# Row numbers of a product-key lookup picked from shells, half by wide instructions and half by fused ones

### What does this kernel compute?

```python
scores, idx = jax.lax.top_k(sim, PK_TOPK)              # 16 of 64, in both halves
idx0 = idx[0]
idx1 = idx[1] * NUM_KEYS
index = (idx0[..., :, None] + idx1[..., None, :]).reshape(b, n, HEADS, PK_TOPK * PK_TOPK)
score = (scores[0][..., :, None] + scores[1][..., None, :]).reshape(b, n, HEADS, PK_TOPK * PK_TOPK)
final_scores, pk_idx = jax.lax.top_k(score, FINAL_TOPK)
final_indices = jnp.take_along_axis(index, pk_idx, axis=-1)
final_scores = jax.nn.softmax(final_scores, axis=-1)
...
k = jnp.einsum('bnhk,bnhkd->bnhd', kv_scores, keys_table[ind])
v = jnp.einsum('bnhk,bnhkd->bnhd', kv_scores, values_table[ind])
```

### What does the change do?

The row numbers of the pairs leave the tile of the sums (`pairs` keeps the sums alone) and go to `pair_rows`, for the 7 gathered heads only, in another order of cells: first the 8 cells that can hold the best four, then the 12 more that can hold places five to eight, then the other 30. `cell_no` holds each position's number in the old order. The first eight places are picked by six wide instructions: compare, multiply and add up over 7 heads x 4 places x 8 cells, then over 7 x 4 x 20. Only the last eight places have the fused instruction, 56 a tile, over all 50 cells, now in 7 pieces. The pairs take 7 + 14 instructions instead of 7; `front` keeps 32 pieces, the last five empty instead of two. 28 small copies at the start lay out `cell_no`.

```diff
+SHELLS = (((0, 1, 0, 4), (1, 1, 0, 2), (2, 2, 0, 1)),
+          ((0, 1, 4, 4), (1, 1, 2, 2), (2, 2, 1, 1), (4, 4, 0, 1)),
+          ((0, 1, 8, 8), (1, 1, 4, 4), (2, 1, 2, 3), (3, 1, 2, 2), (4, 1, 1, 2), (5, 3, 1, 1), (8, 8, 0, 1)))
+NEAR = (8, 20, NC)
...
-FRONT_STEPS = 256
-FRONT_REST = 2
+FRONT_STEPS = 220
+FRONT_REST = 5
...
-OH_PIECES = 11
+OH_PIECES = 7
...
-        onehot = sims[:, 0:HG * TOPK * NC].rearrange("p (h k c) -> p h k c", h=HG, k=TOPK)
+        onehot = sims[:, 0:HG * 8 * NC].rearrange("p (h k c) -> p h k c", h=HG, k=8)
+        near = [sims[:, HG * 8 * NC + NG * 4 * at:HG * 8 * NC + NG * 4 * (at + n)].rearrange("p (h k c) -> p h k c", h=NG, k=4) for at, n in ((0, NEAR[0]), (NEAR[0], NEAR[1]))]
...
-        pairs = sb("pairs", [TILE, 2, HV, NC])
+        pairs = sb("pairs", [TILE, HV, NC])
+        pair_rows = sb("pair_rows", [TILE, NG, NC])
...
+                            nc.vector.tensor_copy(cell_no[:, at:at + n], iota[:, first:first + n]).then_inc(setup, 1)
...
-                        out = pr[:, :, at:at + rn * n].rearrange("p g (r n) -> p g r n", r=rn)
-                        own.step(nc.vector.tensor_tensor(out, f0[:, :, r0:r0 + rn].unsqueeze(3).to_broadcast([TILE, R, rn, n]),
-                                                         f1[:, :, 0:n].unsqueeze(2).to_broadcast([TILE, R, rn, n]), ALU.add))
+                        own.step(nc.vector.tensor_tensor(pairs[:, :, at:at + rn * n].rearrange("p g (r n) -> p g r n", r=rn),
+                                                         half[0][:, 0, :, r0:r0 + rn].unsqueeze(3).to_broadcast([TILE, HV, rn, n]),
+                                                         half[1][:, 0, :, 0:n].unsqueeze(2).to_broadcast([TILE, HV, rn, n]), ALU.add))
...
+                    at = 0
+                    for shell in SHELLS:
+                        for r0, rn, c0, n in shell:
+                            own.step(nc.vector.tensor_tensor(pair_rows[:, :, at:at + rn * n].rearrange("p g (r n) -> p g r n", r=rn),
+                                                             half[0][:, 1, ND:HV, r0:r0 + rn].unsqueeze(3).to_broadcast([TILE, NG, rn, n]),
+                                                             half[1][:, 1, ND:HV, c0:c0 + n].unsqueeze(2).to_broadcast([TILE, NG, rn, n]), ALU.add))
+                            at += rn * n
                     yield
...
+                    for q in range(2):
+                        n, ks = NEAR[q], slice(4 * q, 4 * q + 4)
+                        shape = [TILE, NG, 4, n]
+                        one = near[q]
+                        own.step(nc.vector.tensor_tensor(one, cell_no[:, 0:n].unsqueeze(1).unsqueeze(1).to_broadcast(shape), placef[:, :, ks].unsqueeze(3).to_broadcast(shape), ALU.is_equal))
+                        own.wait()
+                        own.step(nc.vector.tensor_tensor(one, one, pair_rows[:, :, 0:n].unsqueeze(2).to_broadcast(shape), ALU.mult))
+                        own.wait()
+                        own.step(nc.vector.tensor_reduce(rowf[:, :, ks], one, AX.X, ALU.add))
+                    yield
+                    own.wait()
                     for piece in range(OH_PIECES):
-                        for j in range(piece * NG * TOPK // OH_PIECES, (piece + 1) * NG * TOPK // OH_PIECES):
-                            hh, kk = divmod(j, TOPK)
-                            own.step(nc.vector.scalar_tensor_tensor(out=onehot[:, hh % HG, kk, :], in0=iota[:], scalar=placef[:, hh, kk:kk + 1], in1=pairs[:, 1, ND + hh, :],
-                                                                    op0=ALU.is_equal, op1=ALU.mult, accum_out=rowf[:, hh, kk:kk + 1]))
+                        for j in range(piece * NG * 8 // OH_PIECES, (piece + 1) * NG * 8 // OH_PIECES):
+                            hh, kk = divmod(j, 8)
+                            own.step(nc.vector.scalar_tensor_tensor(out=onehot[:, hh % HG, kk, :], in0=cell_no[:], scalar=placef[:, hh, 8 + kk:9 + kk], in1=pair_rows[:, hh, :],
+                                                                    op0=ALU.is_equal, op1=ALU.mult, accum_out=rowf[:, hh, 8 + kk:9 + kk]))
                         yield
                         own.wait()
```

More of the change, by code:

```diff
@@ L276, in tower @@
         iota = sb("iota", [TILE, NC])
+        cell_no = sb("cell_no", [TILE, NC])
         wk = sb("wk", [D, R * NK])
@@ L370, in tower @@
         bstep = sem("b_vector_step")
-        SETUP = 15
+        SETUP = 43
         consts_in, setup = sem("a_consts_in"), sem("a_setup")
@@ L1127, in _ @@
                 nc.vector.tensor_copy(ident_b[:], k["ident"][:]).then_inc(setup, 1)
+                at = 0
+                for shell in SHELLS:
+                    for r0, rn, c0, n in shell:
+                        for r in range(r0, r0 + rn):
+                            first = sum(CUTS[0:r]) + c0
+                            nc.vector.tensor_copy(cell_no[:, at:at + n], iota[:, first:first + n]).then_inc(setup, 1)
+                            at += n
                 nc.vector.tensor_copy(keys_k[:, 0:NC, :], iota[:].unsqueeze(2).to_broadcast([TILE, NC, TOPK])).then_inc(setup, 1)
@@ L1368, in front @@
                     own.wait()
-                    f0 = half[0][:].rearrange("p a h k -> p (a h) k")
-                    f1 = half[1][:].rearrange("p a h k -> p (a h) k")
-                    pr = pairs[:].rearrange("p a h k -> p (a h) k")
                     at = r0 = 0
@@ L1384, in front @@
                     for hh in range(HV):
-                        own.step(nc.vector.max(best[:, hh, 0:8], pairs[:, 0, hh, :]))
+                        own.step(nc.vector.max(best[:, hh, 0:8], pairs[:, hh, :]))
                     yield
@@ L1388, in front @@
                     for hh in range(ND, HV):
-                        own.step(nc.vector.max_index(place[:, hh - ND, 0:8], best[:, hh, 0:8], pairs[:, 0, hh, :]))
+                        own.step(nc.vector.max_index(place[:, hh - ND, 0:8], best[:, hh, 0:8], pairs[:, hh, :]))
                     yield
                     for hh in range(HV):
-                        own.step(nc.vector.match_replace(pairs2[:, hh, :], best[:, hh, 0:8], pairs[:, 0, hh, :], LOWEST))
+                        own.step(nc.vector.match_replace(pairs2[:, hh, :], best[:, hh, 0:8], pairs[:, hh, :], LOWEST))
                     yield
```

### What does the profiler show before the change?

One profiled execution on the slowest core, in us unless ns is written; L12 is line 12 of the kernel. 1 busy time (PEld: TensorE's weight loads), 2 busy tenths in 40 slices (PEclk: granted clock), 3 DMA queues, 4 the chain that ended last, 5 costly groups with the idle time before them and its releaser, 6 DMA issues.

```text
span 14992.6 us, 258243 instructions
## 1 busy us (share of the span) xinstructions
PE 11727.3 (78%) x63618; PEld 9951.4 (66%) x63618; DVE 9777.2 (65%) x56119; ACT 8048.7 (54%) x24870; POOL 10610.1 (71%) x11093
## 2 busy tenths in 40 slices
PE   6777878788888888788888877888888888888544
PEld 5666666667667667666766766666676666676433
DVE  4766666666666666666666666676666666666652
ACT  2555555555555555555555555555555555555432
POOL 1777777777777777777777777777777777777774
PEclk6666666666666656666666666666666666666555
DMA  1222222222222222222222222222222222222221
GB/s 36 76 74 80 80 73 78 79 74 77 78 78 72 79 75 76 79 77 72 79 78 72 81 79 79 73 77 78 74 78 77 74 80 77 73 78 78 78 74 48
DMA packets 599400, 1122.75 MB, mean 75 GB/s; under 512 B 279137, under 2 KB 284595, under 8 KB 597654
## 3 DMA queue, kind: packets, MB, share of 16 engines
q0 software_dynamic: 354816, 727.37, 18.8%
q1 hardware_dynamic: 242966, 377.42, 8.0%
HBM read 1042.37 MB, written 63.72 MB: 74 GB/s over the span
## 4 chain that ended last, share of the span: by engine, by line
PE 37%; DVE 26%; ACT 17%; issue 11%; POOL 8%; DMA 0%; SPq 0%; ACTq 0%; DVEq 0%; POOLq 0%
ACT GW L1024 8%; POOL G L1104 8%; DVE kv_sum L1469 4%; DVE sims L1412 3%; PE ps L552 3%; PE ps_a L753 3%; PE ps L544 3%; PE ps L655 3%; DVE ranks L1350 2%; PE ps_d L765 2%; PE ps L646 2%; ACT P_hid L916 2%; PE ps_d L724 2%; PE ps L599 2%; PE ps L626 2%
## 5 line engine op out<-in xcount | busy, mean ns | idle before, releaser
L1104 POOL DMA_INDIRECT G<-in_table,rows_at x11088 | 10609.8, 957 | 4214.4 <-issue 3308.0
L1024 ACT ACTIVATE GW<-G,weight 128x128 f32<-128x128 f32 x11088 | 3647.9, 491 | 573.7 <-DMA G<-in_table,rows_at 394.9
L1412 DVE SCALAR_TENSOR_TENSOR sims<-iota,placef,pairs 128x50 f32<-128x50 f32 x11088 | 2223.3, 266 | 2.0
L1452 DVE SCALAR_TENSOR_TENSOR E<-ps_d,E 128x256 f32<-128x256 f32 x1584 | 666.2, 421 | 2190.5 <-ACT E L1004 2176.7
L753 PE MATMUL ps_a<-T,E 128*128 128x128 f32 x6336 | 1619.9, 402 | 233.6 <-DVE E L1452 229.6
L1469 DVE TENSOR_REDUCE kv_sum<-GW 128x128 f32<-128x2048 f32 x693 | 1577.0, 2276 | 334.4 <-ACT GW L1024 334.4
L753 PEld LDWEIGHTS ps_a<-T,E 128*128 128x128 f32 x6336 | 1306.3, 287 | 480.7 <-issue 470.8
L765 PE MATMUL ps_d<-sT,c_pick 128*128 128x128 f32 x6336 | 1486.1, 381 | 15.5 <-ACT sims L987 15.5
L765 PEld LDWEIGHTS ps_d<-sT,c_pick 128*128 128x128 f32 x6336 | 1325.2, 290 | 62.6 <-issue 62.6
L916 ACT ACTIVATE P_hid<-ps,nb,rq 99x99 f32<-99x99 f32 (+1 forms) x2048 | 948.3, 476 | 711.1 <-DVE nb L1215 702.4
L599 PE MATMUL ps<-v,PT 99*99 99x64 f32 x6144 | 830.8, 292 | 230.3 <-DVE O L1224 228.6
(11 more groups left out here) (219 smaller groups left out, 22657.1 us busy)
## 6 DMA issues: line engine op xcount, KB each, us to landing
T<-dense_rows SPq DMA_DIRECT2D x792, 256.0 KB
G<-in_table,rows_at POOLq DMA_INDIRECT x11088
kv_rows<-kv_sum SPq DMA_DIRECT2D x99, 512.0 KB
r_kv<-kv_rows SPq DMA_DIRECT2D x64, 792.0 KB
pix<-in_pixT SPq DMA_DIRECT2D x66, 594.0 KB, 4.4
xb<-xn_rows SPq DMA_DIRECT2D x99, 32.0 KB
r_h<-h_rows SPq DMA_DIRECT2D x64, 49.5 KB
r_x<-xn_rows SPq DMA_DIRECT2D x64, 49.5 KB
```

The costliest lines, as they stand in the source:

```text
L1024: ins = nc.scalar.activation(scaled_rows[:, :, j], rows[:, j * 2 * D:(j + 1) * 2 * D], ACT.Copy, scale=weight[b][:, g, j:j + 1])
L1104: pool.indirect_dma_start(G[(b * NG + g) % SLOTS][:, j * 128:(j + 1) * 128], None, c["table"], bass.IndirectOffsetOnAxis(ap=rows_at[b][:, ...
L1412: own.step(nc.vector.scalar_tensor_tensor(out=onehot[:, hh % HG, kk, :], in0=iota[:], scalar=placef[:, hh, kk:kk + 1], in1=pairs[:, 1, ND ...
```

### How long did it take before?

| | |
|---|---|
| median of 3 runs | 15038.83 us (15028.8 to 15049.7) |
| the profiled execution's own time | 14994.58 us |
| its span | 14992.6 us |
| TensorE matmul busy | 11727.3 us, 78% |
| VectorE busy | 9777.2 us, 65% |
| ScalarE busy | 8048.7 us, 54% |
| GpSimd busy | 10610.1 us, 71% |
| granted TensorE clock, mean | 0.635 of full |

### What was predicted before the run?

No engine was taken as full (TensorE 78%, VectorE 65% busy); engines take turns in fixed order. Of 555 us less VectorE time, 20 to 40% gives 110 to 220 us; 110 was taken off: 14,930 us, range 14,790 to 15,050.

### Did it help?

The kernel now needs 1.1% less time.

| | before | after |
|---|---|---|
| median | 15038.74 us (15028.8 to 15049.7, 4 runs) | 14871.46 us (14861.14 to 14874.94, 4 runs) |
| ratio | | 0.9889, 95% interval 0.9874 to 0.9903 |
| the profiled execution | 14994.58 us | 14861.14 us |

The account below looks back on a forecast made before the run.

Parts of the forecast that it names:

- The direction and the size: Whole kernel: 110 us taken off, 14,930 us; chance of faster by over 0.2% 0.74, within 0.2% 0.15, slower 0.11.
- The sum of VectorE's work: VectorE per tile: 11.2 us go, 3.7 come for wide instructions, 1.9 for pairs; net 5.6 us, 555 us over 99 tiles.
- The wide instructions: VectorE, six per tile: compare, product and sum at 0.38 us over 224 elements and 0.73 us over 560, 3.3 us.
- Their waits on each other: VectorE: the six wide instructions waiting for one another, 0.4 us a tile.
- The pairs: VectorE: 14 new instructions at 0.16 us, 2.3 us, minus 0.4 us for halving the old seven; 1.9 us a tile.
- the removed fused instructions: VectorE: 56 of 112 multiply and accumulator-read pairs a tile go, 0.20 us each, 11.2 us a tile.
- The share that lands: Part of saved VectorE time on the path: 20% by the fused line, 40% by all VectorE; gain 110 to 220 us.
- That turns without this work stay bound by TensorE, at a clock of 0.50,: Turns without the fused work: TensorE stays the bound at clock 0.50, a reason given beside taking 110 us off.
- The way to slower: Two fuller turns, 3.4 us a tile or 337 us, land by 40% before TensorE's awaited multiply: 15,170 us; slower chance 0.11.

### Why was the prediction right, and where its steps were off?

**The main cause.** The kernel became 167 us faster (15038.74 to 14871.46 us) because half of the fused compare-and-multiply instructions left VectorE's queue, and with them turns 24 to 28 of the 32 that a tile takes became empty of such instructions. There they had stood between the links of a serial chain of the image's layers. Of the 4.6 us that three tiles became shorter, turns 24 to 28 gave 5.0; the other turns together took 0.4 more. With nothing but 56 of the 112 fused instructions a tile left out, and the rest spread over the old 11 turns, the kernel before was 239 us faster (15036.55 to 14797.81 us). The changed kernel stays some 70 us behind that: it has six wide instructions and a longer making of the pairs, and its 56 fused instructions stand in seven turns and not in eleven.

**The direction and the size.** The forecast was 14,930 us, 109 us under the median of before, in a range of 14,790 to 15,050. The time fell inside it, and the gain was half as large again as forecast. That the forecast came as close as this is in part luck: the work taken out was larger than its sum, and one share was set for work whose worth differs from turn to turn.

**The sum of VectorE's work** was 5.6 us a tile, 555 us in all; the page shows 634, or 6.4 a tile. The wide instructions were sized well: 0.38 and 0.73 us were forecast for one operation over 224 and over 560 elements, 3.3 us for three of each, and 3.38 us were measured (1.16 and 2.22). Their waits on each other were put at 0.4 us a tile and took 0.14 (13.6 us over 99 tiles). (The Trainium skill, "VectorE: DVE Perf Modes", section "The TRN2 errata — SBUF-src ops pay a fixed extra latency per instruction", states (N+151)/0.96 for the duration of an fp32 tensor_tensor; an estimate by it is 741 ns for 560 elements and 391 ns for 224. The traces agree, with 732 to 751 and 382 to 394 ns; the sum over the same elements took as long, 736 and 386 ns.) The pairs were mis-sized: forecast at 1.9 us more a tile, they cost 103 us over 99 tiles in the run with them alone, 1.0 us. The fourteen new ones have 14 to 56 elements, not 7 to 56, and come every 0.10 us (all fourteen in 1.40 us) and not every 0.16, though the smallest show 166 ns each. And the removed fused instructions cost 0.19 us each, not 0.20 (the rest of the sum: 634 + 335 + 103 = 1072 us for 5544).

**The share that lands** was taken as one number, 20% for the fused line and 40% for all of VectorE, and then set at the low end. Measured, it was 26% (167 of 634). This was the weak step, because there is no such number. The first 56 fused instructions a tile to go, out of the kernel before, gave 239 us for 1032 us of work, 23%. The second 56, out of the changed kernel, gave 143 us for 1062, 13%. And moving the same instructions into fewer turns, with no work added, cost 151 us (changed kernel, 4 turns of 14 instead of 7 of 8: 15022.52 us) and 141 us (kernel before, 8 turns of 14 instead of 11 of 10: 15181.45 us). Where VectorE is busy 17.5 of 20 us, in turns 15 to 19, 3.5 us more of work made the stretch 2.7 us longer, in one second tile (3.4 and 2.5 us in the mean). The tiles come in threes, one three to a pair of images. Where TensorE is busy 23 of 24 us, in turns 24 to 28 of the second of three, 4 us less bought nothing. In the third, where no engine is full but the work is serial, 4.0 us less bought 2.2 at the same granted clock of 0.50 (19.47 to 17.29 us), and 3.7 where the clock had risen to 0.67 (15.74 us). The Trainium skill, "Perfetto Trace Analysis", section "Optimization Strategy", says that the most-contended engine can change over time and that gaps are to be read within each such regime. The trace agrees on the first: VectorE is the fullest engine in turns 15 to 19 (17.5 of 20 us) and TensorE in turns 24 to 28 of the second tile (23 of 24 us).

**That turns without this work stay bound by TensorE, at a clock of 0.50,** was read from one window of 10 us and doesn't hold in general. In turns 29 to 0 of one second tile, which never had fused instructions, the clock was 0.92 before the change and TensorE was busy 13.2 of 16.0 us:

```profile
7199.36:7215.39 16.03, 13.22 (x114) 11.89 (x112) 8.42 (x19) 12.96 (x55) 12.11 (x13) 0.92 0.31 90
```

Of turns 24 to 28, which the change empties, TensorE fills those of the second tile only.

**The way to slower**, two fuller turns in front of what TensorE waits for, was a real mechanism, but priced too high. It was put at 135 us for the two turns. All that sets the changed kernel behind the kernel before with half of its fused instructions left out is some 70 us, and this holds the closer standing of the rest too. The wide instructions replaced fused ones in a stretch whose VectorE busy time stayed the same (17.5 us). The longer pairs by themselves lay within the scatter (15050.17 us, 0.9995 to 1.0024). Turns 6 to 10, which hold them, did become 2.8 us longer over three tiles for 2.8 us more of VectorE's work, and turns 11 to 14 behind them 1.9 us shorter.

**Not foreseen, and not the cause.** The row numbers come three turns earlier and GpSimd waits 206 us less. With three empty turns put back before the copy, GpSimd waited 57 times again, 115 us of the 206 came back, and the kernel took 14878.03 us: the gain stayed. With the earlier copy and all 112 fused instructions, packed into 8 turns to make room for it, the kernel was 141 us slower than before. GpSimd then waits for free buffers instead (882 us against 487). The mean clock isn't the cause either. In executions at the same mean clock the changed kernel took 14869.43 us (0.639), and a kernel with all 112 fused instructions, the longer pairs and the late copy 15016.2 us (0.639) and 15044.57 us (0.640). And the kernel with the three empty turns had 0.651 and 105 us less of TensorE time than the changed one, and took as long. In that kernel a small loss by the late copy and a small gain by the clock could cancel; but the kernel before with 56 of its fused instructions left out kept the late copy as it was, and was 239 us faster. Within turns 24 to 28 of the third tile the clock did carry a part: it rose from 0.52 to 0.62 in the mean, and at the same clock 2.2 us were won, of a mean of 3.1.

What stays open: how the 70 us divide between the wide instructions, the pairs (between no cost and 36 us alone) and the closer standing of the remaining fused instructions, and whether the clock rose because of the thinner queue (it did in the kernel before with half of the fused instructions left out too, 0.644 to 0.649 against 0.630 to 0.637).

### What carries over to other kernels?

In a kernel that interleaves several streams in fixed turns, price a change stretch by stretch: cut the trace at an instruction that recurs every few turns, and ask in each stretch which engine is full or which chain is serial. Work on the second-busiest engine was worth about three quarters of itself here in a stretch that this engine fills (2.7 us for 3.5), about half between the links of a serial chain (2.2 us for 4.0 at the same clock), and nothing where TensorE was full, so where the remaining work is put counts as much as its amount. An instruction on the chain before is not all lost time: without it the engine may wait for the next one, as VectorE did for ScalarE here. A long wait that vanishes from another engine's list is no gain until a run has put it back, and two windows are only compared when they have the same granted clock.

### What did the runs show of the hardware?

- VectorE started a small tensor_tensor (14 to 56 elements a partition, fourteen in 1.40 us) every 0.10 us where nothing waits between them, though each shows 166 to 204 ns; the durations of single small instructions must not be added.
- A fused compare-and-multiply over 50 elements with its accumulator read shows 266 and 80 ns, but the pair took 0.19 us of VectorE's busy time (1072 us for 5544).
- A tensor_reduce over 560 elements to 28 took 736 ns, as long as a tensor_tensor of 560 (732 and 751 ns).
